# Writing the last experts' rows into the output, placing table loads by hand, reordering the first convolution group, and splitting weights earlier

## The diff under test

The second residual is now the output itself, so the second round's adds go there and the last copy is gone. The extra rows behind both residuals, and the DMAs that cleared them, are gone; the indirect adds get a bounds check that drops indices outside. ScalarE runs a dummy activation in four places, to load the tables of Exp and Silu there. The first steps of the convolution pipeline are written out as `fill()` on ScalarE and TensorE: the exps of a tile come two tiles behind its tanh, and group 1's normed rows and sums come ahead of the pipeline's loop. VectorE makes the first group's second product ahead of group 1's means, and GpSimd's shift of group 1 waits for the first group's subtractions. The second round's first weights are loaded within the convolution stage, and the first expert's are split before its last scatters.

```diff
-    resid = [nc.dram_tensor(f"resid{r}", (NT * P + CAP, C), ...).ap() for r in range(2)]
+    resid = [nc.dram_tensor("resid", (NT * P, C), ...).ap(), out.rearrange("b t c -> (b t) c")]
...
+        unread = sb("unread", [P, GT])
... SyncE
-            for r in range(2):
-                eng.dma_start(resid[r][NT * P:, :].rearrange("(t p) c -> p t c", p=P), zeros)\
-                   .then_inc(s["zero_late"], 16)
...
             def expert_io(r):
-                if r:
-                    eng.wait_ge(s["y_copied"], chunk(E // 2 - 1, 1, NC - 1, 0))
-                    for b in range(2):
-                        load_weights(0, b)
...
+                if g == 2:
+                    eng.wait_ge(s["y_copied"], chunk(E // 2 - 1, 1, NC - 1, 0))
+                    for b in range(2):
+                        load_weights(0, b)
...
             for n in range(2):
                 eng.wait_ge(sent[n], sent_by(E // 2, 1))
-            rows = NT * P // 4
-            out_rows = out.rearrange("b t c -> (b t) c")
-            for n in range(4):
-                eng.dma_start(out_rows[rows * n:rows * (n + 1), :].rearrange("(a t) c -> a (t c)", a=P),
-                              resid[1][rows * n:rows * (n + 1), :].rearrange("(a t) c -> a (t c)", a=P))\
-                   .then_inc(s["stored"], 16)
-            eng.wait_ge(s["stored"], 16 * 4)
... GpSimd
                             resid[r], bass.IndirectOffsetOnAxis(send_at[b][:, t:t + 1], 0), yb[b][:, t, :], None,
-                            compute_op=ALU.add).then_inc(sent[b], 16)
+                            bounds_check=NT * P - 1, oob_is_err=False, compute_op=ALU.add).then_inc(sent[b], 16)
...
-            eng.wait_ge(s["zero_late"], 16 * (E + 2))
+            eng.wait_ge(s["zero_late"], 16 * E)
...
                 if g + 1 in ALL:
+                    if g == 0:
+                        eng.wait_ge(s["sub_ready"], tile(*row(0), GT - 1))
                     shift_x(*row(g + 1))
...
                 if g == NG:
                     scatter(*row(g - 2), 1, range(6, 8))
+                    split_weights(0, 0, 1)
...
             settle(B - 1, 1)
-            split_weights(0, 0, 1)
             experts(1)
... ScalarE
+            def load_table(func):
+                eng.activation(unread[:, :], minus_half[:, :], func)
+
+            eng.wait_ge(s["consts_pool"], 2)
+            load_table(ACT.Exp)
             eng.wait_ge(s["w_att"], 16 * 6)
...
+            load_table(ACT.Silu)
             experts(0)
+            load_table(ACT.Exp)
...
-            for g in range(-2, NG + 1):
+            def fill():
+                z_rows(*row(0))
+                tanh(*row(0), 0)
+                tanh(*row(0), 1)
+                z_rows(*row(1))
+                for j in range(2, GT):
+                    tanh(*row(0), j)
+                    exp(*row(0), j - 2)
+                exp(*row(0), GT - 2)
+                exp(*row(0), GT - 1)
+
+            fill()
+            for g in range(0, NG + 1):
...
+            load_table(ACT.Silu)
             experts(1)
... VectorE
                 if late:
                     divide(*row(g - 1))
+                if g == 0:
+                    product(*row(g), 1)
                 if next_:
                     means(chain, *row(g + 1))
-                if now:
+                if now and g:
                     product(*row(g), 1)
... TensorE
-            for g in range(-2, NG + 1):
+            def fill():
+                turn_z(*row(0))
+                for j in range(GT):
+                    logit(*row(0), j)
+                    if j >= 2:
+                        turn_e(*row(0), j - 2)
+                turn_e(*row(0), GT - 2)
+                turn_e(*row(0), GT - 1)
+                turn_z(*row(1))
+
+            fill()
+            for g in range(0, NG + 1):
```

More of the change, by code:

```diff
@@ L58, in hybrid_block @@
     slots = [nc.dram_tensor(f"slots{r}", (SLOTS, SLOT_W), fp32, kind="Internal").ap() for r in range(2)]
-    resid = [nc.dram_tensor(f"resid{r}", (NT * P + CAP, C), fp32, kind="Internal").ap() for r in range(2)]
+    resid = [nc.dram_tensor("resid", (NT * P, C), fp32, kind="Internal").ap(), out.rearrange("b t c -> (b t) c")]
     ci_pad = nc.dram_tensor("ci_pad", (C, B, PADROW), fp32, kind="Internal").ap()
     x_v = x.rearrange("b (t p) c -> p (b t) c", p=P)
-    out_v = out.rearrange("b (t p) c -> p (b t) c", p=P)
     slots_v = [m.rearrange("(e t p) c -> e p t c", p=P, e=E) for m in slots]
-    resid_v = [m[0:NT * P, :].rearrange("(t p) c -> p t c", p=P) for m in resid]
+    resid_v = [m.rearrange("(t p) c -> p t c", p=P) for m in resid]
     with ExitStack() as ctx:
@@ L227, in hybrid_block @@
             "y_ready", "y_copied", "ids_copied",
-            "x_kept", "x_convolved", "x_stored", "stored",
+            "x_kept", "x_convolved", "x_stored",
             "var_z", "rstd_z", "z_ready", "zT_ready", "ci_ready",
```

## The computation

```python
x = x + attn_a(layernorm(x))     # linear attention, 16 heads of 8
x = x + ffn(layernorm(x))        # experts, first round
x = x + attn_b(layernorm(x))     # causal 31-tap convolution with softmax weights
x = x + ffn(layernorm(x))        # experts, second round

def ffn(x):                      # E = 8 experts, K = 2 per token
    xf = layernorm(x) * ln_gamma + ln_beta
    top_v, top_i = top_k(xf @ router_w.T, 2)         # softmax over the two
    C = ceil(T * K * 1.25 / E)                       # 1280 slots an expert
    buf[expert * C + pos] = xf[token]                # only where pos < C
    g, u = split(buf @ w12)                          # 128 -> 2 x 512
    y = (silu(g) * u) @ w3                           # 512 -> 128
    out[token] += y * weight

def attn_b(x):
    avg = cumsum(x, axis=1) / (1, 2, 3, ...)
    dyn, gate = split(avg per head @ W_pe + b_pe)    # 31 taps each
    w = softmax(stt_energy + sigmoid(gate) * dyn)
    conv = sum over k of w[k] * avg shifted by 30 - k
    v = conv @ W_fc.T + x                            # x: the normed input
    return layernorm(v) * gamma + beta
```

## Where the time went without the edit

| what | value |
|---|---|
| median of 3 runs | 1004.72 us |
| profiled execution's own time | 1005.55 us |
| its span | 1003.7 us |
| granted TensorE clock, mean | 0.855 of full speed |
| busy: TensorE, VectorE, ScalarE, GpSimd | 777.6, 648.3, 320.1, 572.4 us |
| 160 indirect adds of the experts (L560) | 251.7 us, 1573 ns each, 92.6 us idle before them |
| 64 products of the convolution (L1181) | 145.8 us, 2284 ns each, 7.1 us idle before them |
| table loads of ScalarE: L711, L661, L774 | 6, 1 and 1, each 1283 ns |

### Its profile

The page is one execution under the profiler, slowest core; times in us unless marked ns, Lnnn a source line. Parts: engine busy times, 40 slices in busy tenths (PEclk is TensorE's granted clock), DMA queues, the critical chain, the costliest instruction groups (busy, mean ns, idle before and its releaser), DMA issues. The chain is left out here.

```text
span 1003.7 us, 15721 instructions
## 1 busy us (share of the span) xinstructions
PE 777.6 (77%) x5281; PEld 615.7 (61%) x5296; DVE 648.3 (65%) x1574; ACT 320.1 (32%) x688; POOL 572.4 (57%) x477
## 2 busy tenths in 40 slices
PE   3767662399999995687887878879651699999992
PEld 2656552399999995343443434434311699999992
DVE  4778776458454552478998999999872255555541
ACT  1322111244444441323414324233121344444440
POOL 5236677258877776111163734636365467777773
PEclk9978555599999998788887979979875799999997
DMA  9993121234555433640414415135003244444434
GB/s 201 229 219 92 56 64 55 73 39 91 96 92 88 90 41 57 149 95 1 105 34 94 104 34 117 44 83 121 17 30 105 63 80 85 86 85 84 85 35 102
DMA packets 106242, 85.87 MB, mean 86 GB/s; under 512 B 12545, under 2 KB 89729, under 8 KB 106113
## 3 DMA queue, kind: packets, MB, share of 16 engines
q1 hardware_dynamic: 79040, 66.02, 27.3%
q0 software_dynamic: 27136, 19.02, 14.2%
HBM read 47.72 MB, written 39.39 MB: 87 GB/s over the span
## 5 line engine op out<-in xcount | busy, mean ns | idle before, releaser
L560 POOL DMA_INDIRECT resid<-yb,send_at x160 | 251.7, 1573 | 92.6 <-DVE yb L1055 48.1
L1385 PE MATMUL bank<-xbT_hi,w_lo 128*128 128x256 f32 x640 | 196.0, 306 | 4.7 <-DVE xbT_lo L1036 4.5
L1387 PE MATMUL bank<-xbT_hi,w_hi 128*128 128x256 f32 x640 | 182.5, 285 | 0.0
L1386 PE MATMUL bank<-xbT_lo,w_hi 128*128 128x256 f32 x640 | 182.4, 285 | 0.0
L1045 DVE TENSOR_TENSOR hid<-silu_g,bank 128x512 f32<-128x512 f32 x160 | 109.7, 686 | 95.0 <-PE bank L1387 67.2
L1410 PE MATMUL bank<-w_sb,hid 128*128 128x128 f32 x1280 | 155.6, 275 | 0.0
L711 ACT ACTIVATE silu_g<-bank 128x512 f32<-128x512 f32 x160 | 94.2, 589 | 177.2 <-PE bank L1387 176.9
L1181 DVE TENSOR_TENSOR arena_w<-taps,arena 128x2048 f32<-128x2048 f32 x64 | 145.8, 2284 | 7.1 <-ACT arena L774 5.4
L1410 PEld LDWEIGHTS bank<-w_sb,hid 128*128 128x128 f32 x1280 | 149.8, 192 | 0.0
L522 POOL DMA_INDIRECT slots<-xf,scatter_at x64 | 95.9, 1498 | 73.3 <-DVE scatter_at L1028 52.4
L1385 PEld LDWEIGHTS bank<-xbT_hi,w_lo 128*128 128x128 f32 x640 | 123.7, 193 | 6.5 <-DVE xbT_lo L1036 5.1
(11 more groups left out here) (174 smaller groups left out, 1209.2 us busy)
## 6 DMA issues: line engine op xcount, KB each, us to landing
taps<-ci_pad SPq DMA_DIRECT2D x56, 257.5 KB, 5.6
slots<-arena_w SPq DMA_DIRECT2D x16, 650.0 KB, 12.4
xb<-slots SPq DMA_DIRECT2D x16, 650.0 KB, 6.8
w_sb<-w12T SPq DMA_DIRECT2D x16, 512.0 KB, 3.8
w_sb<-w3T SPq DMA_DIRECT2D x16, 256.0 KB, 4.1
resid<-X SPq DMA_DIRECT2D x16, 256.0 KB, 2.3
resid<-yb,send_at POOLq DMA_INDIRECT x160, 3.3
taps<-ci_pad SPq DMA_DIRECT2D x8, 257.0 KB, 8.0
```

The costliest lines, as they stand in the source:

```text
L560: eng.indirect_dma_start(resid[r], bass.IndirectOffsetOnAxis(send_at[b][:, t:t + 1], 0), yb[b][:, t, :], None, compute_op=ALU.add).then_in ...
L1385: eng.matmul(to, ws[1], xs[0], start=True, stop=False)
L1386: eng.matmul(to, ws[0], xs[1], start=False, stop=False)
L1387: return eng.matmul(to, ws[0], xs[0], start=False, stop=True)
```

## Expected

Three stretches, each with another bound: the copies at the end, VectorE in the first convolution group, the start and turn to the experts. 1004.7 - 9.8 - 4.8 - 1.0 - 0.4 = 988.7 us, range 984.5 to 993.0.

## Timing with the edit

The edit saved 1.2% of the run time.

The changed kernel took 994.08 us (median of 4 runs, 991.68 to 995.36) beside 1005.31 us for the kernel before (4 runs): ratio 0.988, 95% interval 0.9856 to 0.9904 (9.7 to 14.5 us). The medians differ by 11.2 us where 16 had been predicted, and the measured time is 1.1 us above the range. The profiled execution had a span of 991.1 us.

The account below looks back on a forecast made before the run.

Parts of the forecast that it names:

- the last copies: Program end: the four residual-to-output copies, about 10.2 us, fall away whole while the adds stay; 9.8 us taken.
- The reordered group: First convolution group, VectorE the bound afterwards: shorter waits for exps and sums, about 4.8 us, kept by later groups.
- The first half: First convolution group: exps between the tanhs bring the last exp to about 426 instead of 428.4, 2.5 us less.
- The second: First convolution group: the second product ahead of the means nearly fills VectorE's wait of 3.12 us with its 2.28.
- the two terms: The end's copies, 9.8 us, and the first convolution group's reordering, 4.8 us.
- The start: Kernel start: the 1.28 us table load between TensorE's first transposes and their copy leaves the path, 1.0 us.
- the tables: The start's table load leaves the path, 1.0 us; the Silu loops' tables with a freer port may bring 0.4.
- the split weights: Turn to the experts: splitting weights early gains little, since TensorE waits there for the gathered rows.
- the turn to the experts: Where the experts begin: a freer port and the tables of the Silu loops may bring 0.4 us.
- the freer port: Turn to the experts: a freer port, together with the Silu loops' tables, may bring 0.4 us.
- The rival: 160 indirect adds: bounds check lengthens each; 1 us more would cost 67 us, about 1072 us; little weight, slower 0.02.

Follow-up runs that it names:

- The end's edit alone: Kernel before with only the second residual as output, extra rows and last copies gone, and bounds check on indirect adds: 999.32 us beside 1004.03, ratio 0.995.
- the reorder alone: Kernel before with only the first convolution group reordered, GpSimd's shift held back and Exp table loaded ahead: 1001.08 us, ratio 0.997.

## Afterwards

### Why the prediction was wrong

**The main cause: the last copies hid another wait.** Most of the gain is the removal of the copies, 6.8 of the 12.6 us between the first two traces, and it was smaller than forecast. The prediction took the time from the last add's landing to the end, 10.2 us, as the copies' and let 9.8 of it go. GpSimd's drain, an instruction at the end of the program that lasts beyond the engine's own adds, had ended 3.6 us after the adds had landed all along, unseen behind the copies. With the copies gone SyncE, which closes the program, stands waiting for it: the span ends 6.7 us after the last add's issue, where it had ended 13.5 us after it, so the end gave 6.8 us in the first pair of traces of the two kernels and 6.4 in the second. The end's edit alone took the kernel down by 5.0 us (2.8 to 7.3). With the adds of the last expert left out, GpSimd's drain was over early and the span ended 0.3 us after VectorE's last copy, so the wait goes with GpSimd's last adds and not with ending a program. That term was put in 3.0 us too large by the traces: SyncE's wait had been read as if no other engine still had something to finish.

**The reordered group: right on the order, wrong on the bound.** The prediction took 2.5 us out of VectorE's wait of 5.41 for the exps and 2.28 out of its wait of 3.12 for TensorE's sums, 4.8 in all, since VectorE is the bound in later groups. The first half came: VectorE's first product with the taps came on average 2.0 us sooner after the reload of X (the rows read back behind the first expert round), 31.1 us without the reorder and 29.1 with it. The second did not. VectorE made its second product at once, but the bound of this group had moved to TensorE, which now waited 3.62 us for the means that VectorE makes behind the products; its granted clock was then 0.50 (1.2 GHz) and its next products, the logits of the second group, took 2.08 and 1.91 us instead of 1.13 and 1.02. From VectorE's first product to its reciprocal, behind TensorE's 32 matmuls that sum the tap weights, it took 19.1 to 19.2 us in four traces with the reorder, and 16.9 to 17.5 in three without. So the stretch from the reload of X to the store of the first group's rows was 84.00, 84.16 and 84.35 us without the reorder, and 83.83, 83.73, 85.00 and 82.34 with it: about 0.4 us less on average, not 4.8. With five more matmuls in TensorE's waits the clock stayed at 1.00 up to those 32 matmuls, the part from the first product to the reciprocal fell to 16.63 us, and the whole stretch to 80.78. That is 3.4 us less than without the reorder, so in that one trace not even a full clock gave the 4.8. The time of the reorder alone, 3.0 us less (1.0 to 4.9), does not exclude 4.8 for the kernel as a whole; in the group's own stretch the traces show 0.4.

**Luck: what stood in for it.** The later groups of the convolution stage, whose work on TensorE and VectorE the change leaves as it was, took 4.96 us less in the changed kernel's first trace (from the first group's store to the seventh's), so that the shortfall of the two terms shows only in part; the other stretches together gave 7.6 us. The kernel before had three long groups in that execution (42.4, 41.8 and 41.8 us, against 40.0, 40.5 and 40.9). In its second trace, with the same program, none was long (240.74 us from the first to the seventh store, against 240.79 and 240.76 in the changed kernel). Whether the reorder also makes long groups rarer stays open. In the same stretch the end's edit alone had 242.93 us, the reorder alone 243.27, the reorder with the added matmuls 240.80 and the changed kernel without its last adds 240.78: long groups come with the reorder and without, and single executions don't settle how often. Nor is it shown that the later groups keep a lead of the first in the medians: the added matmuls made the first group 2.95 us sooner in the traces, and the two medians are 1000.69 and 1001.08 us.

**The start, the tables, the split weights: small, as said, but not resolved.** ScalarE's first copy came 1.26 us earlier (1.0 was put in). X was reloaded 1.42 and 1.86 us earlier in the two pairs, which is less than the spread of 3.1 us among executions with the same instructions up to there. Part of it goes with the dropped rows: from the first round's last add to the reload of X it is 2.78 us instead of 3.36. Table loads went from 8 to 4, each 1283 ns. The Trainium skill, "ScalarE: Activation LUTs", section "What ACT_TABLE_LOAD costs", adds a drain of about 1380 ns to every switch of tables; the trace does not show it here, since the load at 384.92 starts 0.02 us behind the activation before it and takes 1.28, and the next activation starts at 386.21. The early split left TensorE's first expert product waiting 1.56 us instead of 2.10 behind its transpose, and the transpose itself waited 18.51 us for the gathered rows instead of 18.36: these were the bound, as predicted. The 0.4 us put on the turn to the experts is not seen: from the seventh store to the last add's issue it was 262.70 us before and 263.47 after in the first pair, 262.67 and 262.56 in the second; no run tests the freer port that it counted on.

**The rival.** That the bounds check would lengthen each add fell: 1562 and 1572 ns with it, 1573 without.

### What to carry to other kernels

Before the last wait of a program is valued, list what every engine has still to finish, drains included: what ends second is what the change can reach. A sum of one engine's waits is a gain only if no other engine takes the bound over, and a TensorE that gets a new wait can come back at half clock and eat the lead (here 3.62 us of waiting, then 2.08 us for products that had taken 1.13). Where one program's executions differ by 5 us, a second trace of the unchanged kernel belongs ahead of any reading of stages that the change doesn't touch.

### What the runs showed of the hardware that was not expected

- GpSimd's drain at the end of the program lasts until 4.9 us after the profile's end of the last indirect add (990.8 against 985.98; 969.8 against 964.85), and until 5.3 us after it where the adds' unused rows are not dropped (997.1 against 991.76). The drains of VectorE and SyncE took 0.46 and 0.013 us.
- An indirect add is 1.56 us long in the profile, and SyncE saw the last one landed 3.26 us after its issue (990.20 to 993.46), or 2.8 in the changed kernel, which drops the unused rows (984.42 to 987.2). With the last expert's adds left out, the last add is another expert's and landed after 3.3 us (963.29 to 966.6) with the same bounds check, so that the drop shortens it is not shown. The Trainium skill, "Perfetto Trace Analysis", section "DMA Instruction — SWDGE (GPSIMD)", says that the profile ends such a DMA when its descriptors are written and not when the data has moved; the trace agrees, with 1.56 against 3.26.
- TensorE's granted clock fell to 0.50 although the profile has the engine busy throughout: in the changed kernel it was busy for all 4.00 us of each window from 432 to 452, and the logits at 444.42, right behind the 32 matmuls of the weighing, again took 2.05 us. In the kernel before the same 32 matmuls were followed by logits of 1.10 us at a clock of 1.00, so the cause of this second fall stays open.
- The same program took 999.23 to 1009.25 us in 29 runs on one chip.
